# Denominators of the attention from the keys' product with themselves, and a new order of the work around them

**Trace summary.** How to read it: one execution, slowest core, us unless ns; L and a number is a source line. 1 busy time by engine, 2 the same in 40 slices (tenths; PEclk the granted TensorE clock), 3 DMA queues, 4 the chain that set the end, 5 groups by cost and what they waited for, 6 DMA issues and landing times.

```text
span 212.9 us, 4357 instructions
## 1 busy us (share of the span) xinstructions
PE 181.6 (85%) x1403; PEld 116.1 (55%) x1404; DVE 132.7 (62%) x384; ACT 92.0 (43%) x190; POOL 65.3 (31%) x76
## 2 busy tenths in 40 slices
PE   3979989997996989999887795789999999998550
PEld 2555545554563556567565574546776766655430
DVE  2776779999999796323656959534546543534510
ACT  3335475655474655110331350216647755664200
POOL 0188898101000000000000000630665545656522
PEclk9999999999999999999999999999999999999966
DMA  4839700000000000199910037220212431134430
GB/s 122 286 56 356 247 3 0 3 3 2 3 0 3 3 2 3 69 319 373 367 58 2 28 103 258 95 81 3 49 33 37 69 64 42 36 49 48 62 42 6
DMA packets 14458, 18.01 MB, mean 85 GB/s; under 512 B 2454, under 2 KB 11211, under 8 KB 14315
## 3 DMA queue, kind: packets, MB, share of 16 engines
q1 hardware_dynamic: 11323, 14.22, 20.2%
q0 software_dynamic: 2832, 3.51, 9.7%
q10 hardware_dynamic: 288, 0.07, 0.1%
HBM read 15.24 MB, written 3.12 MB: 86 GB/s over the span
## 4 chain that ended last, share of the span: by engine, by line
DVE 33%; DMA 28%; PE 21%; issue 11%; ACT 3%; POOL 1%; SPq 1%; POOLq 0%; DVEq 0%
DMA out_dram<-A_space,dest_i 23%; DVE arena L761 8%; DVE arena L752 5%; PE ps L1158 4%; PE ps L1232 4%; DVE arena L747 4%; PE ps L1218 4%; DMA x2n_rows<-y 2%; PE ps L1328 2%; DMA x_sb<-x_dram 2%; DVE ss L795 2%; DVE qk_space L788 2%; DMA gT<-x2n_rows,token_i 2%; ACT yT L561 2%; DVE acc L781 1%
## 5 line engine op out<-in xcount | busy, mean ns | idle before, releaser
L573 ACT ACTIVATE arena<-ps,ones_c 125x626 f32<-125x626 f32 x40 | 29.2, 783 | 19.4 <-PE ps L1141 19.4
L1343 PE MATMUL ps<-arena,hT_uT 128*128 x112 | 28.7, 402 | 3.8 <-DVE y_rows L1038 3.4
L505 POOL DMA_INDIRECT out_dram<-A_space,dest_i x14 | 22.2, 1587 | 31.2 <-DMA out_dram<-A_space,dest_i 23.3
L655 ACT ACTIVATE hT_uT<-ps,cols_sb 128x128 f32<-128x128 f32 x56 | 16.0, 368 | 29.5 <-PE ps L1336 29.5
L489 POOL DMA_INDIRECT gT<-x2n_rows,token_i x1 | 1.3, 1297 | 86.0 <-DVE token_i L1002 86.0
L1328 PE MATMUL ps<-arena,yT 128*128 x56 | 26.5, 597 | 0.6 <-issue 0.3
L1343 PEld LDWEIGHTS ps<-arena,hT_uT 128*128 128x128 f32 x112 | 21.1, 198 | 7.9 <-issue 5.4
L761 DVE TENSOR_TENSOR arena<-arena,w 128x630 f16<-128x630 f16 (+1 forms) x48 | 21.4, 486 | 0.0
L1165 PE MATMUL ps<-zeros 128*128 128x313 bf16 x107 | 18.4, 321 | 3.4 <-DMA cst_sb<-cst_dram 3.4
L650 ACT ACT_TABLE_LOAD x13 | 16.7, 1283 | 9.6 <-issue 8.9
L1141 PE MATMUL ps<-qkT 32*125 32x313 f32 x160 | 17.7, 473 | 0.8 <-ACT arena L573 0.8
(11 more groups left out here) (196 smaller groups left out, 269.6 us busy)
## 6 DMA issues: line engine op xcount, KB each, us to landing
arena<-fw_dram SPq DMA_DIRECT2D x16, 512.0 KB, 7.9
qk_space<-fb_dram SPq DMA_DIRECT2D x1, 1024.0 KB, 11.2
wqkv_sb<-wqkvT_dram SPq DMA_DIRECT2D x2, 384.0 KB, 4.9
x2n_rows<-y SPq DMA_DIRECT2D x5, 125.0 KB
out_dram<-acc SPq DMA_DIRECT2D x1, 625.0 KB
gw_sb<-gw_dram SPq DMA_DIRECT2D x2, 256.0 KB, 5.1
x_sb<-x_dram SPq DMA_DIRECT2D x2, 224.0 KB, 4.1
cst_sb<-cst_dram SPq DMA_DIRECT2D x1, 433.0 KB, 5.4
```

The lines of the kernel that those rows point to most:

```text
L505: nc.gpsimd.indirect_dma_start(out=out[:, :], out_offset=bass.IndirectOffsetOnAxis(ap=dest_i[:, g:g + 1], axis=0), in_=y_all[:, g * C:(g + ...
L573: nc.scalar.activation(P[:, n % SLOTS, :, 0:HALF], ps[0:R, b:b + 2, 0:HALF], ACT.Square, bias=ones_c[0:R, 0:1]).then_inc(squares_ready, 1)
L1343: last = nc.tensor.matmul(ps[:, 3, 0:C], hT_t[:, m, :], arena[:, bass.ds(e * EXPERT + (KC * HID + m * C), C)], start=(m == 0), stop=(m == ...
```

**Old kernel.**

| | before |
|---|---|
| median of 3 runs | 213.73 us (213.56 to 214.95) |
| profiled execution: its own time | 214.83 us |
| its span in the trace | 212.9 us |
| PE / DVE / ACT / POOL busy | 181.6 / 132.7 / 92.0 / 65.3 us |

**Reference program.**

```python
# xn: x after a layer norm, 625 rows of 256; 8 heads of 32 columns
def _L0_mix_ref(x, Wqkv, bqkv, Wproj, bproj, temperature):      # x = xn[None]
    A, Bc, Cc = (0.5, 1.0, 1.0)
    scale = float(D) ** 0.25
    q, k, v = ...                       # x @ Wqkv.T + bqkv, cut into heads
    q = q * scale
    v1 = concatenate([ones(B, H, N, 1), v], axis=-1)
    qn = _normalize(q) * (scale * temperature)
    kn = _normalize(k) * scale
    vN = v1 / N
    kv_mod = einsum('bhni,bhnj,bhne->bhije', kn, kn, vN)
    kv = einsum('bhnd,bhne->bhde', kn, vN)
    vsum = sum(vN, axis=-2)[:, :, None, :]
    y = A * einsum('bhni,bhnj,bhije->bhne', qn, qn, kv_mod) \
        + scale ** 2 * Bc * einsum('bhnd,bhde->bhne', qn, kv) + scale ** 4 * Cc * vsum
    y_norm, y = (y[..., :1], y[..., 1:])
    y = y / y_norm
    return y, transposed to rows, @ Wproj.T + bproj

xn = _layernorm(x)
x = x + gnn(xn, edges) + mix(xn)        # gnn: sum over 20,625 weighted edges, two linear layers with batch norms
x = x + ffn(_layernorm(x))              # the two best of 8 experts for each row
```

**Patch.** The product with ones (the second half of W) and `y_out` go. In their place: G multiplies the keys of each set of heads with themselves and with a column of ones, VectorE masks the result to the heads' own blocks (`gram_out`), D0 to D4 multiply the queries of a row tile with it, VectorE multiplies by the queries and sums over a head in two pieces (`denominators`) and inverts, ScalarE widens the inverses over a head's 32 columns (`spread`, at X), and R0 to R3 turn them into a PSUM bank with the identity as the moving side. ScalarE moves each numerator out of PSUM (`raw_y`), VectorE scales it (`y_scaled`). G, D and R all use PSUM bank 5. LOOP has a new order, without the nine warming matmuls (Z). In the projection, a row tile's bias add is issued ahead of the tile before's normalisation, ScalarE's order is changed to match, and its first square is taken before the loop. The preparation of the edge weights moves from POOL to VectorE, between these steps, and POOL's checks of the edges are shortened. Left out below: declarations, semaphores, constants, and the branch for edges outside their window.

```diff
@@ -98,39 +98,42 @@
 UNITS = 2 * BURSTS
-CONSTS = 9
+CONSTS = 10
 LOOP = """
-S0 T3 Z S1 W0 S2 T4 W1 E S3 E W2
-S4 E E S5 W3 W4
-S6 E E E S7 W5 W6
-S8 E E E S9 W7 W8
-S10 E E E S11 W9
-S12 E E S13 W10 W11 W12
-S14 E E E S15 W13 W14
-S16 E E E S17 W15 W16
-S18 E E E S19 W17 W18
-W19
+S0 T3 S1 W0 G S2 E W1
+S3 D0 T4 E E S4 E W2 D1
+S5 W3 E S6 E D2 W4 E
+S7 W5 D3 S8 E D4 W6
+S9 W7 W8 E S10 E W9
+S11 E W10 X S12 E W11 E R0
+S13 W12 E S14 W13 E S15 R1 W14
+S16 E E W15 S17 E W16
+S18 R2 E S19 E E W17 W18
+R3 E E E W19
 """.split()
-def region_places():
-    at, n, unit = [], 0, 0
+def places():
+    at, edges, unit = {}, 0, 0
     for what in LOOP:
...
         elif what == "E":
-            n += 1
-            if n % GROUPS == 0:
-                at.append(unit)
-    assert n == GROUPS_ALL
+            edges += 1
+            if edges % GROUPS == 0:
+                at[f"region {edges // GROUPS - 1}"] = unit
+        else:
+            at[what] = unit
+    assert edges == GROUPS_ALL
     return at
-REGION_AT = region_places()
-Y_AFTER = [6, 15, 20]
-Y_BIAS_AT = [15, 27, 37]
+AT = places()
+SCALE_AFTER = [14, 17, 21]
+Y_BIAS_AT = [33, 37, 39]
+SUMS_AFTER = {5: (0, 2), 10: (2, NT)}
@@ -226,14 +233,15 @@
         temps = sb("temps", [128, H])
-        ones_r = sb("ones_r", [R, D])
         warm_pool = sb("warm_pool", [128, 2])
...
         bv_col = sb("bv_col", [128, KC])
-        den_t = hT_uT[:, 0, 0, 0:PADDED]
-        rden_t = hT_uT[:, 0, 1, 0:PADDED]
-        rden = hT_uT[:, 1, 0, 0:PADDED]
-        den_c = sb("den_c", [128, PADDED // 32])
+        before_mlp = hT_uT[:, :, :, :].rearrange("p a k n -> p (a k n)")
+        GC = 128 + HG
+        gq = before_mlp[0:R, 0:NT * KC * GC].rearrange("p (t m c) -> p t m c", t=NT, m=KC)
+        gram = before_mlp[:, NT * KC * GC:(NT + 1) * KC * GC].rearrange("p (m c) -> p m c", m=KC)
+        own_head = before_mlp[:, (NT + 1) * KC * GC:(NT + 1) * KC * GC + GC]
+        den_rows = sb("den_rows", [R, NT, H])
         y = sb("y", [R, NT, C])
@@ -449,32 +466,19 @@
-            pool.wait_ge(weights_in, 16)
-            then(nc.gpsimd.tensor_tensor(squared, w_sb[:, :], w_sb[:, :], ALU.mult))
-            then(nc.gpsimd.tensor_scalar(in_range, squared, W_MAX * W_MAX, None, ALU.is_lt))
-            then(nc.gpsimd.tensor_tensor(w_near, w_sb[:, :], in_range, ALU.mult))
-            then(nc.gpsimd.tensor_scalar(left, w_near, W_SCALE, None, ALU.mult))
-            then(nc.gpsimd.tensor_copy(w2[:, 0], doubled(left)))
-            then(nc.gpsimd.tensor_tensor(left, left, w2[:, 0, :, 0], ALU.subtract))
-            then(nc.gpsimd.tensor_copy(w2[:, 1], doubled(left)))
-            pool.sem_inc(parts_ready, 1)
-            then(nc.gpsimd.tensor_tensor(left, left, w2[:, 1, :, 0], ALU.subtract))
+            then(nc.gpsimd.tensor_scalar(left, key, -float(KEYS - 1), None, ALU.add))
+            then(nc.gpsimd.tensor_tensor(out_win, left, key, ALU.mult))
+            pool.wait_ge(near_ready, 1)
             then(nc.gpsimd.tensor_scalar(squared, squared, W_MIN * W_MIN, 1.0 / W_SCALE, ALU.is_lt, ALU.mult))
+            then(nc.gpsimd.tensor_tensor(w_far, w_sb[:, :], w_near, ALU.subtract))
+            pool.wait_ge(parts_ready, 1)
+            then(nc.gpsimd.tensor_tensor(left, w_left, w2[:, 1, :, 0], ALU.subtract))
             then(nc.gpsimd.tensor_tensor(left, left, squared, ALU.mult))
-            then(nc.gpsimd.tensor_tensor(w_far, w_sb[:, :], w_near, ALU.subtract))
             then(nc.gpsimd.tensor_tensor(w_far, w_far, left, ALU.add))
-            then(nc.gpsimd.tensor_scalar(out_any, w_far, 0.0, -1.0, ALU.is_equal, ALU.mult))
...
+            then(nc.gpsimd.tensor_scalar(none_far, w_far, 0.0, -1.0, ALU.is_equal, ALU.mult))
             pool.sem_inc(far_ready, 1)
...
@@ -544,27 +548,6 @@
...
-            for u in range(NT):
-                if u >= 2:
-                    qkT_out(u - 2)
-                act.wait_ge(qkv_ps, u + 1)
-                nc.scalar.copy(v[:, u, :], ps[0:R, 5 + 2 * (u % 2), 0:C]).then_inc(v_ready, 1)
-                act.wait_ge(raw_ready, u + 1)
-                nc.scalar.activation(sq[:, u % 2, :], raw[:, u % 2, :], ACT.Square).then_inc(sq_ready, 1)
-                if u + 2 < NT:
-                    xT_out(u + 2)
-                act.wait_ge(ss_ready, u + 1)
-                nc.scalar.activation(nrm[:, u, :], ss[:, u, :], ACT.Sqrt).then_inc(nrm_ready, 1)
@@ -573,6 +556,30 @@
...
+            for u in range(NT):
+                act.wait_ge(qkv_ps, u + 1)
+                nc.scalar.copy(v[:, u, :], ps[0:R, 5 + 2 * (u % 2), 0:C]).then_inc(v_ready, 1)
+                if u >= 2:
+                    qkT_out(u - 2)
+                if 1 <= u < NT - 2:
+                    xT_out(u + 2)
+                act.wait_ge(raw_ready, u + 1)
+                nc.scalar.activation(sq[:, u % 2, :], raw[:, u % 2, :], ACT.Square).then_inc(sq_ready, 1)
+                if u == 0:
+                    xT_out(2)
+                if u == NT - 1:
+                    square(0)
+                act.wait_ge(ss_ready, u + 1)
+                nc.scalar.activation(nrm[:, u, :], ss[:, u, :], ACT.Sqrt).then_inc(nrm_ready, 1)
@@ -587,22 +594,47 @@
+            def gq_out(t):
+                act.wait_ge(gq_ps, t + 1)
+                nc.scalar.copy(gq[:, t], ps[0:R, 5, 0:KC * GC].rearrange("p (m c) -> p m c", m=KC)).then_inc(gq_ready, 1)
+            def spread():
+                act.wait_ge(rden_ready, 1)
+                nc.scalar.copy(gq[:, :, :, 0:128].rearrange("p t m (j d) -> p (t m) j d", d=D),
+                               den_rows[:, :, :].rearrange("p t (m j) -> p (t m) j", m=KC).unsqueeze(3)
+                               .to_broadcast([R, NT * KC, HG, D])).then_inc(spread_ready, 1)
+            def raw_y(g):
+                m, a = g // 2, g % 2
+                act.wait_ge(pv_done, (g + 1) * NT)
+                nc.scalar.copy(v_col[:, :], ps[:, 4, HALF:HALF + 1]).then_inc(v_col_ready, 1)
+                act.wait_ge(v_col_ready, g + 1)
+                nc.scalar.activation(yT[:, m, a * HALF:(a + 1) * HALF], ps[:, 4, 0:HALF],
+                                     ACT.Identity, bias=v_col[:, 0:1]).then_inc(raw_out, 1)
...
             for n in range(UNITS):
-                square(n)
-                if n == 1:
-                    qkT_out(3)
-                if n == 3:
-                    qkT_out(4)
+                if n:
+                    square(n)
+                for t in range(3, NT):
+                    if AT[f"T{t}"] == n:
+                        qkT_out(t)
+                for t in range(NT):
+                    if AT[f"D{t}"] == n:
+                        gq_out(t)
+                for g in range(3):
+                    if AT[f"W{g * NT + NT - 1}"] == n:
+                        raw_y(g)
+                if AT["X"] == n:
+                    spread()
                 for g in range(3):
...
                 for r in range(REGIONS):
-                    if REGION_AT[r] == n:
+                    if AT[f"region {r}"] == n:
                         region_out(r)
-            for r in range(REGIONS):
-                if REGION_AT[r] >= UNITS:
-                    region_out(r)
+            raw_y(3)
             y_biased(3)
@@ -780,35 +813,87 @@
-            def normed(t):
+            def q_and_k(t):
+                return qk[:, t, :].rearrange("p (a c) -> p a c", a=2)[:, :, 0:C].rearrange("p a (h d) -> p a h d", d=D)
+            def factors(t):
                 dve.wait_ge(nrm_ready, t + 1)
...
                 then(nc.vector.reciprocal(nrm[:, t, :], nrm[:, t, :]))
-                then(nc.vector.tensor_tensor(nrm[:, t, :], nrm[:, t, :], t_mul[:, :], ALU.mult))
-                nc.vector.tensor_tensor(qk[:, t, :].rearrange("p (h d) -> p h d", d=D),
-                                        raw[:, t % 2, :].rearrange("p (h d) -> p h d", d=D),
-                                        nrm[:, t, :].unsqueeze(2).to_broadcast([R, 2 * H, D]), ALU.mult).then_inc(qk_normed, 1)
+                return mark(nc.vector.tensor_tensor(nrm[:, t, :], nrm[:, t, :], t_mul[:, :], ALU.mult))
+            def normed(t):
+                nc.vector.tensor_tensor(q_and_k(t),
+                                        raw[:, t % 2, :].rearrange("p (a h d) -> p a h d", a=2, d=D),
+                                        nrm[:, t, :].rearrange("p (a h) -> p a h", a=2).unsqueeze(3)
+                                        .to_broadcast([R, 2, H, D]), ALU.mult).then_inc(qk_normed, 1)
+            def weight_squares():
+                dve.wait_ge(weights_in, 16)
+                then(nc.vector.tensor_tensor(squared, w_sb[:, :], w_sb[:, :], ALU.mult))
+            def weight_near():
+                nc.vector.scalar_tensor_tensor(w_near, squared, W_MAX * W_MAX, w_sb[:, :], ALU.is_lt, ALU.mult).then_inc(near_ready, 1)
+            def weight_high():
+                dve.wait_ge(near_ready, 1)
+                nc.vector.tensor_scalar(w2[:, 0], w_near.unsqueeze(2).to_broadcast([128, TILES, 2]), W_SCALE, None,
```

(186 more changed lines are left out.)

**Estimate beforehand.** VectorE and PE were taken to limit in turn, PE alone at the end. Gains of 6 (PE's loop), 2 (earlier start) and 1 (POOL) made 9 us, 0.5 lost to handoffs: 205.2 us, range 201 to 210.

**Outcome.** Faster: a run takes 3.7% less time than it did.

| | before | after |
|---|---|---|
| median | 214.34 us (4 runs) | 208.66 us (205.74 to 209.06, 4 runs) |
| ratio to before | | 0.963, 95% interval 0.956 to 0.971 |
| span of the profiled execution | 212.9 us | 207.2 us |
| end of the aggregation (chain that ended last) | 99.52 us | 93.95 us |

The account below looks back on a forecast made before the run.

Parts of the forecast that it names:

- Net, PE has about 6 us less in the loop.: Loop on TensorE: 11.3 us of ones' products and about 1.2 of warming removed, 6.5 added; about 6 us less.
- The tail that PE worked alone shrinks: End of the loop, where PE works off a backlog alone: shorter, since bursts no longer pile up; no separate size.
- Issuing the next bias add before this tile's normalisation ... 2 us.: Row tiles ahead of the loop: hides about 0.6 us four times, weight preparation takes back 0.5; 2 us gained.
- POOL finishes sooner ... about 1.: VectorE's pairs that took 1.49 us beside POOL go at 0.80 once POOL finishes sooner; about 1 us gained.
- 0.5 lost again to the new handoffs.: Ten new handoffs through one PSUM bank, between PE and ScalarE or VectorE: 0.5 us lost from the gain.
- The rival forecast: Ten handoffs through one PSUM bank each hold PE over a microsecond: the 9 us go, 216 us; chance of slower 0.05.

**Why the prediction was right, and where its sum was not.**

The direction and the range were right: 205.2 us forecast, 201 to 210 the range, 208.66 measured, against 214.34. That the sum came so near is in part luck: it booked 6 us of TensorE work and no wait, and what came was 1.5 us of work and 4.1 us of waits. The main cause of the gain is that TensorE no longer waits in the loop and starts it earlier, not that it has much less to do. Between the scores that follow the start of the loop and the end of the aggregation the kernel before needed 69.76 us, of which TensorE was busy 65.03; with the nine warming matmuls put back into the changed kernel, the same piece of work took 64.17 us, of which it was busy 63.56. The two lines, before first:

```profile
29.76:99.52 69.76, 65.03 (x841) 38.73 (x842) 55.75 (x140) 34.75 (x53) 8.16 (x11) 1.00 0.15 51
```

```profile
28.18:92.35 64.17, 63.56 (x746) 40.65 (x746) 50.60 (x125) 39.59 (x66) 0.70 (x1) 1.00 0.16 56
```

Of the 5.6 us between them 4.1 are idle time that went (4.73 to 0.61) and 1.5 is work; another 1.6 come from the earlier start (29.76 to 28.18). That makes 7.2 us at the end of the aggregation. In the profile of the kernel as changed, an execution of 209.06 us in which the clock fell, it is 5.6. Of the 4.73 us, 2.9 were the values' product waiting for the inversion and scaling on VectorE to free its bank, and 1.1 the edge products waiting for one-hot matrices; in the changed kernel neither waits.

- **"Net, PE has about 6 us less in the loop."** This step was mis-sized, and it is the term of the sum that failed. It took 11.3 us off for the products with ones (half a burst, 0.56 us, 20 times) and 1.2 for the warming, and added 6.5. But 9.7 came back, not 11.3: 20 bursts at about 1.14 us were 22.8, and without the ones 16 at 0.67 and two pairs at 1.19 are 13.1. And the additions were priced by columns alone: at the full clock the key products took 2.43 us (forecast 2.2), the five query products 2.99 and the four spreadings 3.21 (forecast 2.2 each), 8.6 in all. Small groups of matmuls cost more than their share of a long one: a burst takes 0.67 us among other work and 0.60 in a pair. The net was 1.1 us. Leaving out the warming added little: from the start of the first scores to the first burst it was 3.80 us without it and 4.05 with it, as the second scores then waited for ScalarE's squares.
- **"The tail that PE worked alone shrinks."** Right, and more than was booked. The sum held only work taken off, and no wait of TensorE; the waits were the larger part (4.1 us). The old order of the loop saved up bursts for the end while TensorE waited for VectorE earlier; before, it was busy 39.67 of the 44 us from 36 to 80, and now 44.00. That TensorE work alone was not the limit before is shown by the kernel before with four fifths of the ones' products left out: about 8.6 us less of TensorE work by the 0.54 us of a half burst, and only 3.3 us faster (211.62 against 214.88). That it is the limit now is shown by the query products computed twice: 2.2 us more work, 1.7 us more time (208.61 against 206.94, both with the warming matmuls).
- **"Issuing the next bias add before this tile's normalisation ... 2 us."** This is the earlier start of the loop, and it was right. The last normalisation before the loop moved from 29.99 to 28.22 us, although the first bias add was 0.35 us later; on TensorE 1.6 us of the 2 booked came through. With the bias adds put back behind the normalisation the kernel took 209.75 us, 2.8 more than the 206.94 with them ahead (both with the warming). In the traces the last normalisation came 2.44 us later, four times the 0.61 us of a bias add as booked, and the first scores 1.84; most of what is left of the 2.8 is the clock, which fell behind a gap of 2.33 us.
- **"POOL finishes sooner ... about 1."** The mechanism is there: POOL's preparation ends at 28.3 instead of 38.2 us, and the first pair of one-hot multiplications now takes 0.79 us to the start of the next operation (29.76 to 30.55), where before three beside POOL took 1.00, 0.93 and 1.49 and one behind it 0.80. But VectorE's pace is no longer the limit: it now waits 2.8 us for free buffers and 1.4 for the key products. What this part is worth by itself was not tried. The Trainium skill, "SBUF — State Buffer", "SBUF: two separate sides", has VectorE and POOL lock each other out of a shared pair of ports, a whole instruction at a time, where VectorE reads two SBUF inputs and POOL's instruction reads SBUF too; the fall from between 0.93 and 1.49 us to 0.80 when POOL is done agrees with that in direction.
- **"0.5 lost again to the new handoffs."** The wrong loss. This was for the ten times that the one PSUM bank goes from TensorE to another engine and back. TensorE waits for none of them: from 28 to 84 us its only wait in the loop is 0.2 us, of scores for ScalarE's squares. The rival forecast, 216 us with each handoff holding TensorE, did not come; the order puts scores, bursts or edges between a product and its use.
- **What no step had: the clock.** The nine warming matmuls were booked as 1.2 us saved. Without them TensorE's granted clock was at 0.50 from 29.2 to 32.6 us in one trace, and from 27.0 to 33.8 in another; before the first fall TensorE had stood idle for 0.87, 0.46 and 0.17 us between 24.3 and 28.2. The key products took 3.69 us instead of 2.43 in the one and 4.35 in the other. Against the kernel with the warming, the aggregation started 1.6 and 1.9 us later. How much of the 3.5 us that the forecast missed is the clock's is open. The medians differ by 1.1 us in six runs each on one chip (208.67 as changed, 207.53 with the warming) and by 1.7 in the first four each (208.66 and 206.94), but over all ten runs each the times overlap almost wholly (205.74 to 209.63 and 206.35 to 209.32), so the times do not show it. Nor does the mean clock alone tell the time: with 0.987 the changed kernel took 205.74 us once and 207.77 another time. The Trainium skill, "TensorE: Matmul & The Clock Gate", Terms, prices a stretch at the lower level at its length times one minus the ratio: by that rule the first trace's 3.4 us cost 1.7. The trace agrees: a burst and the key products took 4.70 us there (1.01 and 3.69) and 3.10 at the full clock, 1.6 more.

Not settled: how the 4.1 us of vanished idle time divide between VectorE's relief (two transposes, a widening copy and small steps per set and half, about 2.6 us, four times), ScalarE freeing the bank in VectorE's place, and the new order of the loop. These were not run apart, nor was the move of the weight preparation from POOL to VectorE.

**What to carry to other kernels.**

Where two engines take turns as the limit, book the waits of the one that you relieve as well as its work, and look for the order that saves work up for the end; here the waits gave 4.1 us, and the matmuls removed less those added 1.5. Once an engine has no idle time left, what is added to it shows nearly in full (1.95 of 2.2 us here), a lower clock too: look at PEclk, slice by slice, before filler matmuls are counted as a saving. And price small groups of matmuls by measured groups of the same size, not by their columns.

**What the runs showed of the hardware that was not expected.**

TensorE's clock fell to its lower level with no single gap over 0.87 us before it, in a stretch in which TensorE was busy 2.6 of 4 us (24 to 28 us of the changed kernel), and in a second trace, at 27.0 us, behind gaps of 0.67 and 0.36 us. With nine bf16 matmuls of 313 columns (1.37 us) behind gaps of 0.25 to 0.73 us, it stayed at 1.00 there in all three traces taken. Where the gap ahead of the scores was 2.33 us it fell before these matmuls had started. A f32 product that took 2.43 us at 1.00 took 3.69 and 4.35 us where most of it ran at 0.50. All this is from single traces; the times alone do not show that the matmuls keep the clock up.
